# A two-pass mixture-of-experts kernel: the expert stage without its loop, a ring of eight tiles instead of five, and each gather issued ahead of a scatter

## The chip, the cores and the metric

The kernel runs on one core of a Trainium2 chip. The core's engines run at the same time and meet only at semaphores: TensorE (PE) multiplies, VectorE (DVE), ScalarE (ACT) and GpSimd (POOL) do elementwise work, and SyncE (SP) issues transfers and waits for them. GpSimd also issues the indirect transfers here. The metric is the time of one execution on the device, in microseconds (us).

## The reference, cut to what matters

Four layers are added one after the other to a stream of 4096 tokens of width 256, each on the layer-normed stream: banded attention, a mixture of experts, linear attention, and the same mixture of experts again (the same weights). The change touches only the mixture:

```python
logits = einsum('bsd,de->bse', x, Wg) + bg          # 8 experts
vals, idx = top_k(softmax(logits / 5.0), 2)         # 2 experts for each token
gates = mask / (sum(mask) + 1e-9)
h = gelu(einsum('bsd,edh->besh', x, W1) + b1)       # width 256 -> 512, per expert
out = einsum('besh,ehd->besd', h, W2) + b2          # 512 -> 256
y = einsum('bse,besd->bsd', gates, out)             # x + y goes on
```

## The kernel before

The program is a row of stages: attention, mixture 1, linear attention, mixture 2. A mixture has three stages. The first writes the normed rows to a table in DRAM and computes the logits. The second chooses two experts for each token and sorts the 8192 pairs of token and expert into `SLOT_TILES` = 71 tiles of 128 slots, each tile belonging to one expert. The third, `mixture_experts`, is the expert stage, and the only one that the change touches. It runs twice, once in each mixture; each run is called a pass here, and its tiles are counted from 0 to 70.

In the expert stage every engine walks over the tiles, in an order that is written out by hand, with a semaphore for each hand-over:

- GpSimd gathers the 128 rows of tile s from the table (`gather`, L1032, into a ring of buffers `xg`) and later adds the 128 result rows to the output in DRAM (`add`, L1039, a scatter that accumulates). A gather of tile s + RING waits until ScalarE has used the ring's buffer (`f_ys`), an add until the result is scaled (`f_ys`) and until SyncE has allowed it (`s_clear`).
- SyncE allows the add of tile s when earlier adds that may touch the same rows have landed (`free`, L1057 to L1061). Tiles of one expert hold different tokens, so their adds may overlap; at the first tile of another expert, and at the first tiles of a pass, the add before must have landed.
- TensorE transposes the gathered rows (`turn`, L1152), multiplies by W1 (`product` through `multiply`: L243, L245 and L248, three products of high and low parts), transposes the hidden rows (L1189) and multiplies by W2. Its order in step s is W1 of tile s, turn of tile s+1, W2 of tile s-1, transposes of h of tile s.
- ScalarE rounds the turned rows (L1075), applies GELU twice (L1088, L1089), and scales the result by the gate (L1096) into a ring `y_sc` of the same length.
- VectorE adds the biases (L1124, L1132) and forms the low parts (L1110 for x, L1138 for h).

GpSimd's and SyncE's code is written out for all 71 tiles. TensorE, ScalarE and VectorE go through `over_slots`: tiles 0 to 9 are written out, tiles 10 to 69 are six turns of a hardware loop with `TURN` = 10 tiles in its body, and tile 70 and the tail are written out again. So each of these three engines comes to a seam at tiles 10, 20, 30, 40, 50, 60 and 70: it enters the loop, starts another turn, or leaves it. The expert's number of a tile is read into a register (`value_load`, L1105 on VectorE and L1160 on TensorE). Inside a turn it is read one tile ahead; at the start of a turn nothing has been read ahead (`step.first`), and it is read there.

Of the kernel before, what the change touches and what calls it, by code (L numbers as in the profile page):

```python
# [41 lines left out]
RING = 5  # L42
TURN = 2 * RING
assert (SLOT_TILES - 1) % TURN == 0 and SLOT_TILES % 2 == 1
HEADS = 16
# [70 lines left out]
def _program(nc, ctx, x, w_qkv, bqkv_cols, b_qkv, ln_w, ln_b, wq_t, bq_cols, wk_t, b_k, wv_t, b_v, wo_t, b_o,  # L116
# [865 lines left out]
    def mixture_experts(n, total, w1_lo, w2_lo, b1_sb, b2_sb, idx, expert, order):  # L982

        with ExitStack() as c:
# [21 lines left out]
            def over_slots(eng, step):  # L1006


                def one(s, u):
                    step.first, step.last = u == 0, u == TURN - 1  # L1010
                    step.filled = s // RING if isinstance(s, int) else (TURN // RING) * i + u // RING
                    step.u, step.added = u, (TURN // 2) * (s // TURN if isinstance(s, int) else i) + (u - 1 - RING) // 2 + 1
# [14 lines left out]
            def _(pool):  # L1027
# [41 lines left out]
            def _(act):  # L1069
                def round_slots(s, r):  # L1070

                    act.wait_ge(f_xt, s + 1)
                    if not isinstance(s, int) or s >= 1:
                        act.wait_ge(f_h, s)
# [3 lines left out]
                def step(s, r):  # L1078
                    if not isinstance(s, int) or s >= 1:
                        e = act.value_load(expert[0:1, ds(s - 1, 1)], min_val=0, max_val=EXPERTS - 1)  # L1080
                    if not isinstance(s, int) or s < SLOT_TILES - 1:
                        round_slots(s + 1, (r + 1) % RING)
                    if not isinstance(s, int) or s < SLOT_TILES:
                        act.wait_ge(f_ht, s + 1)
                        if not isinstance(s, int) or s >= 1:
# [4 lines left out]
                    if not isinstance(s, int) or s >= 1:  # L1090
# [12 lines left out]
            def _(dve):  # L1103
# [539 lines left out]
```

## Time and profile before

| | us |
|---|---|
| median of 3 runs | 1088.32 |
| lowest, highest | 1086.97, 1089.26 |
| the profiled execution | 1090.38 |
| its span, from first to last instruction | 1088.3 |
| TensorE busy in the span | 897.7 (82%) |
| GpSimd busy in the span | 515.3 (47%) |
| VectorE, ScalarE busy in the span | 641.4 (59%), 431.6 (40%) |

The views are read in this order: first the busy time by stretch, which says which engine is full in the expert stage; then the timeline of one engine, in which a regular step shows as a constant distance between starts, and everything else as a deviation from it; then what ended the idle time in front of an instruction, in square brackets at the end of its row. "issue" there is time in which the engine waited for nothing that the profile shows.

### The profile page before, as it was taken

The page shows a single profiled execution, that of the slowest core. Times are in us where ns is not written, and L with a number is a line of the kernel's source. Part 1 is how long each engine was busy: PE and PEld are TensorE (multiplying, and loading weights), DVE is VectorE, ACT ScalarE, POOL GpSimd, SP SyncE. Part 2 cuts the span into 40 slices and gives each one's busy share as a digit, 9 for nine tenths or more (in the row PEclk, how much of TensorE's full clock was granted, in tenths as well). Part 3 has the DMA queues.
Part 4 walks back from the last instruction along what each step waited for, and adds up shares of the span by engine and source line. Part 5 has one row for each costly group of instructions (what it writes and reads, how often), then busy time and mean ns, then how long its engine had stood idle before and what let it go on. Part 6 is the DMA issues. An engine that isn't in the chain of part 4 may idle for free. (4 is left out here: it accounts for less than half of the span.)

```text
span 1088.3 us, 21799 instructions
## 1 busy us (share of the span) xinstructions
PE 897.7 (82%) x5432; PEld 757.3 (70%) x5433; DVE 641.4 (59%) x1646; ACT 431.6 (40%) x851; POOL 515.3 (47%) x353
## 2 busy tenths in 40 slices
PE   4798986184799999999918997985479999999995
PEld 3687875132589888888817776873137889888985
DVE  5667875538355555555537774774544555555553
ACT  2444441142245554545413332223314545455543
POOL 0656766200277777777621110000014777777764
PEclk9898997695699999999959999997759999999998
DMA  8534243399144444444343000137952444444443
GB/s 287 198 110 142 96 153 118 110 286 361 36 71 80 69 75 71 73 74 74 64 126 96 1 0 1 50 106 224 301 228 50 74 76 70 73 75 77 75 69 46
DMA packets 88896, 118.81 MB, mean 109 GB/s; under 512 B 15312, under 2 KB 75216, under 8 KB 88336
## 3 DMA queue, kind: packets, MB, share of 16 engines
q1 hardware_dynamic: 59056, 78.58, 21.4%
q0 software_dynamic: 27264, 37.82, 21.4%
q10 hardware_dynamic: 2528, 1.85, 0.7%
q8 instruction: 21, 0.34, 0.1%
q14 instruction: 27, 0.22, 0.1%
HBM read 71.00 MB, written 47.22 MB: 109 GB/s over the span
## 5 line engine op out<-in xcount | busy, mean ns | idle before, releaser
L1032 POOL DMA_INDIRECT m_xg<-row_table,m_idx x142 | 151.6, 1067 | 186.6 <-issue 113.8
L1138 DVE TENSOR_TENSOR m_ht_lo<-m_ht,m_ht_hi 128x512 fp32r<-128x512 f32 x142 | 98.5, 694 | 152.0 <-ACT m_ht L1089 152.0
L1088 ACT ACTIVATE m_ht_hi<-bank 128x512 fp32r<-128x512 f32 x142 | 84.9, 598 | 219.2 <-PE bank L1189 219.2
L1039 POOL DMA_INDIRECT out_x<-m_y_sc,m_idx x71 | 112.8, 1588 | 61.3 <-ACT m_y_sc L1096 35.2
L1039 POOL DMA_INDIRECT sum<-m_y_sc,m_idx x71 | 112.6, 1586 | 59.7 <-ACT m_y_sc L1096 32.4
L1124 DVE TENSOR_TENSOR m_h<-bank,m_b 128x512 f32<-128x512 f32 x142 | 97.3, 685 | 25.3 <-issue 18.8
L243 PE MATMUL bank<-w_hi,m_xt_hi 128*128 x284 | 102.6, 443 | 6.5 <-issue 5.1
L243 PE MATMUL bank<-w_hi,m_ht_hi 128*128 x568 | 103.2, 304 | 1.5 <-ACT m_ht_hi L1088 1.5
L1132 DVE TENSOR_TENSOR m_y<-bank,m_b 128x256 f32<-128x256 f32 x142 | 60.2, 424 | 55.4 <-PE bank L248 53.7
L248 PE MATMUL bank<-w_hi,m_ht_lo 128*128 x568 | 91.5, 284 | 0.0
L1189 PE MATMUL bank<-cst,m_h 128*128 128x128 f32 x568 | 86.9, 276 | 5.2 <-DVE m_h L1124 4.9
L245 PE MATMUL bank<-m_w_lo,m_ht_hi 128*128 x568 | 91.1, 283 | 0.0
L245 PE MATMUL bank<-m_w_lo,m_xt_hi 128*128 x284 | 89.8, 398 | 0.0
L248 PE MATMUL bank<-w_hi,m_xt_lo 128*128 x284 | 89.7, 398 | 0.0
L1089 ACT ACTIVATE m_ht<-bank 128x512 f32<-128x512 f32 x142 | 84.2, 593 | 0.0
L1075 ACT ACTIVATE m_xt_hi<-bank 128x256 fp32r<-128x256 f32 x142 | 54.5, 384 | 63.2 <-PE bank L1152 47.5
L243 PEld LDWEIGHTS bank<-w_hi,m_ht_hi 128*128 128x128 f32 x568 | 77.3, 189 | 2.6 <-issue 2.3
L248 PEld LDWEIGHTS bank<-w_hi,m_ht_lo 128*128 128x128 f32 x568 | 78.1, 191 | 0.4
L245 PEld LDWEIGHTS bank<-m_w_lo,m_ht_hi 128*128 128x128 f32 x568 | 77.9, 190 | 0.0
L1096 ACT ACTIVATE m_y_sc<-m_y,m_xg 128x256 f32<-128x256 f32 x142 | 72.4, 510 | 3.8 <-DVE m_y L1132 3.8
L1189 PEld LDWEIGHTS bank<-cst,m_h 128*128 128x128 f32 x568 | 64.4, 141 | 10.8 <-DVE m_h L1124 8.9
L1110 DVE TENSOR_TENSOR m_xt_lo<-bank,m_xt_hi 128x256 fp32r<-128x256 f32 x142 | 59.1, 416 | 12.6 <-ACT m_xt_hi L1075 12.5
(194 smaller groups left out, 1712.8 us busy)
## 6 DMA issues: line engine op xcount, KB each, us to landing
m_w_lo<-w_low SPq DMA_DIRECT2D x8, 2048.0 KB, 8.7
a_stage<-in_w SPq DMA_DIRECT2D x16, 512.0 KB, 5.6
w_low<-a_stage SPq DMA_DIRECT2D x16, 512.0 KB, 2.7
row_table<-m_rows_sb SPq DMA_DIRECT2D x16, 512.0 KB, 3.4
a_x_sb<-in_x SPq DMA_DIRECT2D x8, 512.0 KB, 6.9
sum<-a_x_sb SPq DMA_DIRECT2D x8, 512.0 KB, 4.5
m_x_in<-sum SPq DMA_DIRECT2D x8, 512.0 KB
m_b<-in_b SPq DMA_DIRECT2D x2, 2048.0 KB, 9.7
```

The lines of the kernel that those rows point to most:

```text
L243: pe.matmul(to, hi(k), w_hi(k), start=(k == 0), stop=False)
L245: pe.matmul(to, hi(k), w_lo(k), start=False, stop=False)
L248: mm = pe.matmul(to, lo(k), w_hi(k), start=False, stop=(k == chunks - 1))
L1032: pool.indirect_dma_start(xg[s % RING][:, :], None, table, bass.IndirectOffsetOnAxis(idx[:, s:s + 1], 0)).then_inc(s_g[s % RING], 16)
L1039: pool.indirect_dma_start(total, bass.IndirectOffsetOnAxis(idx[:, s:s + 1], 0), y_sc[s % RING][:, :], None, compute_op=ALU.add).then_inc(s ...
L1088: act.activation(ht_hi[:, :, :], in_bank, ACT.Gelu).then_inc(f_ghi, 1)
L1089: act.activation(ht[:, :, :], in_bank, ACT.Gelu).then_inc(f_gelu, 1)
L1096: act.activation(y_sc[q][:, :], y_sb[:, :], ACT.Copy, scale=xg[q][:, ds(e + D, 1)]).then_inc(f_ys, 1)
L1124: dve.tensor_tensor(h_sb[:, :], bank[1][:, :], b1_sb[:, ds(now, 1), :].rearrange("p a n -> p (a n)"), ALU.add).then_inc(f_hb, 1)
L1132: dve.tensor_tensor(y_sb[:, :], bank[3][:, 0:D], b2_sb[:, ds(before, 1), :].rearrange("p a n -> p (a n)"), ALU.add).then_inc(f_yb, 1)
L1138: dve.tensor_tensor(ht_lo[:, :, :], ht[:, :, :], ht_hi[:, :, :].bitcast(F32), ALU.subtract).then_inc(f_glo, 1)
L1189: mm = pe.transpose(bank[2][:, k * P:(k + 1) * P], h_sb[:, k * P:(k + 1) * P], ident)
```

## The change

RING goes from 5 to 8. The loop in `over_slots` goes: all 71 tiles (and the tail) are written out on TensorE, ScalarE and VectorE, and waits and numbers that were worked out from the loop's index become constants. GpSimd issues the gather of tile s + RING in front of the add of tile s, not behind it. The diff, cut to its core:

```diff
-RING = 5
-TURN = 2 * RING
-assert (SLOT_TILES - 1) % TURN == 0 and SLOT_TILES % 2 == 1
+RING = 8
+assert SLOT_TILES % 2 == 1
...
             def over_slots(eng, step):
-                def one(s, u):
-                    step.first, step.last = u == 0, u == TURN - 1
...
-                    step(s, u % RING)
-
-                for s in range(TURN):
-                    one(s, s)
-                with eng.Fori(1, (SLOT_TILES - 1) // TURN) as i:
-                    for u in range(TURN):
-                        one(TURN * i + u, u)
-                for u in range(2):
-                    one(SLOT_TILES - 1 + u, u)
+                def one(s):
+                    step(s, s % RING)
+
+                for s in range(SLOT_TILES + 1):
+                    one(s)
...
                 for s in range(SLOT_TILES):
-                    add(s)
                     if s + RING < SLOT_TILES:
                         gather(s + RING)
+                    add(s)
...
-                        if not isinstance(s, int) or s >= RING + 1:
-                            act.wait_ge(s_sum[(step.u - 1 - RING) % 2], 16 * step.added)
+                        if s >= RING + 1:
+                            act.wait_ge(s_sum[(s - 1 - RING) % 2], 16 * ((s - 1 - RING) // 2 + 1))
...
-                    if step.first or step.now is None:
-                        step.now = load(s) if not isinstance(s, int) or s < SLOT_TILES else None
-                        step.before = load(s - 1) if not isinstance(s, int) or s >= 1 else None
+                    if s == 0:
+                        step.now, step.before = load(0), None
...
-                        step.now = load(s + 1) if not step.last and (not isinstance(s, int) or s < SLOT_TILES - 1) else None
+                        step.now = load(s + 1) if s < SLOT_TILES - 1 else None
```

GpSimd's rows at the start of a pass, before (`xg` is a gathered tile, `y_sc` a scaled result, `sum_1` the output of mixture 1, `y_gated` the semaphore `f_ys`, `rows_free_to_add_to` the semaphore `s_clear`):

```order
L1032 DMA m1_xg3<-row_table,m1_idx 128x264
L1032 DMA m1_xg4<-row_table,m1_idx 128x264
L1039 DMA sum_1<-m1_y_sc0,m1_idx 5120x256 [waits m1_y_gated]
L1032 DMA m1_xg0<-row_table,m1_idx 128x264 [waits m1_y_gated]
L1039 DMA sum_1<-m1_y_sc1,m1_idx 5120x256 [waits m1_rows_free_to_add_to,m1_y_gated]
L1032 DMA m1_xg1<-row_table,m1_idx 128x264 [waits m1_y_gated]
```

And of the changed kernel, the same place:

```order
L1023 DMA m1_xg6<-row_table,m1_idx 128x264
L1023 DMA m1_xg7<-row_table,m1_idx 128x264
L1023 DMA m1_xg0<-row_table,m1_idx 128x264 [waits m1_y_gated]
L1030 DMA sum_1<-m1_y_sc0,m1_idx 5120x256 [waits m1_y_gated]
L1023 DMA m1_xg1<-row_table,m1_idx 128x264 [waits m1_y_gated]
L1030 DMA sum_1<-m1_y_sc1,m1_idx 5120x256 [waits m1_rows_free_to_add_to,m1_y_gated]
```

Three more gathers stand ahead of the first wait, and in each pair the gather now stands ahead of the add, with the same waits on each.

VectorE's rows at the seam between tile 9 and tile 10, before (`m1_h` is the hidden rows with their bias, `m1_expert` the table of expert numbers):

```order
L1132 TENSOR_TENSOR m1_y<-bank3,m1_b2 128x256
L1138 TENSOR_TENSOR m1_ht_lo<-m1_ht,m1_ht_hi 128x512 [waits m1_gelu]
L1017 UNCONDITIONAL_BRANCH
L1017 ISA
L1105 TENSOR_LOAD m1_expert
L1105 ISA x3
L1105 TENSOR_LOAD m1_expert
L1105 ISA x2
L1121 REGISTER_ALU
L1124 ISA [waits m1_h_t_psum,m1_h_psum]
L1124 TENSOR_TENSOR m1_h<-bank1,m1_b1 128x512
```

And of the changed kernel, the same place:

```order
L1122 TENSOR_TENSOR m1_y<-bank3,m1_b2 128x256
L1096 TENSOR_LOAD m1_expert
L1096 ISA x2
L1128 TENSOR_TENSOR m1_ht_lo<-m1_ht,m1_ht_hi 128x512 [waits m1_gelu]
L1114 ISA [waits m1_h_t_psum,m1_h_psum]
L1114 TENSOR_TENSOR m1_h<-bank1,m1_b1 128x512
```

The branch and two reads of the expert's number between the low part (L1138) and the bias (L1124) are gone, and one read stands ahead of the low part, where every other tile has it.

TensorE's rows at the same seam, before, between the transposes of h of tile 9 and the W1 product of tile 10:

```order
L1189 MATMUL bank2<-cst,m1_h 128x128 x3
L1017 UNCONDITIONAL_BRANCH
L1017 ISA
L1160 TENSOR_LOAD m1_expert
L1160 ISA x2
L1167 REGISTER_ALU
L243 ISA [waits m1_h_biased,m1_xt_hi_ready]
L243 MATMUL bank1<-w1_hi,m1_xt_hi 128x512
```

And of the changed kernel:

```order
L1150 TENSOR_LOAD m1_expert
L1150 ISA x2
L1176 MATMUL bank2<-cst,m1_h 128x128 [waits m1_gelu,m1_h_biased]
L1176 MATMUL bank2<-cst,m1_h 128x128 x3
L242 ISA [waits m1_h_biased,m1_xt_hi_ready]
L242 MATMUL bank1<-w1_hi,m1_xt_hi 128x512
```

Here too the branch is gone, and the read stands ahead of the transposes instead of behind them.

## Rows read from the trace of the kernel before

**Rows 1.** Busy us of PE, PEld, DVE, ACT, POOL; then clock, DMA share, GB/s.

```profile
366.00:402.00 36.00, 35.07 (x240) 31.54 (x239) 20.43 (x40) 18.64 (x40) 26.21 (x21) 1.00 0.45 74
```

**Rows 2.** TensorE's timeline, a regular step: start, duration, line, operation [idle before].

```profile
369.46 0.71 PE L243 MATMUL bank<-w_hi,m_xt_hi 128*128 x2
...
372.94 0.71 PE L243 MATMUL bank<-w_hi,m_xt_hi 128*128 x2
```

**Rows 3.** VectorE's timeline at the seam of tile 50, pass 1.

```profile
465.16 0.68 DVE L1124 TENSOR_TENSOR m_h<-bank,m_b 128x512 f32<-128x512 f32 x1
...
470.40 0.69 DVE L1124 TENSOR_TENSOR m_h<-bank,m_b 128x512 f32<-128x512 f32 x1 [1.66 <-issue]
...
473.57 0.68 DVE L1124 TENSOR_TENSOR m_h<-bank,m_b 128x512 f32<-128x512 f32 x1
```

**Rows 4.** TensorE's timeline at the same seam, transposes of h.

```profile
471.15 0.66 PE L1189 MATMUL bank<-cst,m_h 128*128 128x128 f32 x4 [0.46 <-DVE m_h L1124]
```

**Rows 5.** VectorE's timeline at the seam of tile 10, pass 1.

```profile
320.61 0.69 DVE L1124 TENSOR_TENSOR m_h<-bank,m_b 128x512 f32<-128x512 f32 x1
...
328.48 0.68 DVE L1124 TENSOR_TENSOR m_h<-bank,m_b 128x512 f32<-128x512 f32 x1
```

**Rows 6.** VectorE's timeline, tiles 0 and 70 of pass 1.

```profile
286.76 0.69 DVE L1124 TENSOR_TENSOR m_h<-bank,m_b 128x512 f32<-128x512 f32 x1 [2.76 <-PE bank L248]
...
542.26 0.69 DVE L1124 TENSOR_TENSOR m_h<-bank,m_b 128x512 f32<-128x512 f32 x1 [0.91 <-PE bank L248]
```

**Rows 7.** VectorE's timeline, tiles 0 and 70 of pass 2.

```profile
817.99 0.69 DVE L1124 TENSOR_TENSOR m_h<-bank,m_b 128x512 f32<-128x512 f32 x1 [2.77 <-PE bank L248]
...
1074.24 0.69 DVE L1124 TENSOR_TENSOR m_h<-bank,m_b 128x512 f32<-128x512 f32 x1 [0.92 <-issue]
```

**Rows 8.** VectorE's timeline, tiles 5 and 7 of pass 1.

```profile
304.86 0.68 DVE L1124 TENSOR_TENSOR m_h<-bank,m_b 128x512 f32<-128x512 f32 x1
...
313.64 0.69 DVE L1124 TENSOR_TENSOR m_h<-bank,m_b 128x512 f32<-128x512 f32 x1
```

**Rows 9.** VectorE's timeline, tiles 5, 8, 11 and 12 of pass 2.

```profile
835.45 0.68 DVE L1124 TENSOR_TENSOR m_h<-bank,m_b 128x512 f32<-128x512 f32 x1
...
848.70 0.69 DVE L1124 TENSOR_TENSOR m_h<-bank,m_b 128x512 f32<-128x512 f32 x1
...
860.06 0.68 DVE L1124 TENSOR_TENSOR m_h<-bank,m_b 128x512 f32<-128x512 f32 x1
...
864.05 0.68 DVE L1124 TENSOR_TENSOR m_h<-bank,m_b 128x512 f32<-128x512 f32 x1
```

**Rows 10.** GpSimd's timeline at the start of pass 1: adds 0, 1 and the gather of tile 7.

```profile
294.42 1.62 POOL L1039 DMA_INDIRECT sum<-m_y_sc,m_idx  x1 [8.79 <-ACT m_y_sc L1096]
...
299.11 1.59 POOL L1039 DMA_INDIRECT sum<-m_y_sc,m_idx  x1 [1.76 <-SPq L1064]
...
305.64 1.00 POOL L1032 DMA_INDIRECT m_xg<-row_table,m_idx  x1 [0.30 <-issue]
```

**Rows 11.** GpSimd's timeline, a regular pair and the pair of a new expert.

```profile
385.44 1.59 POOL L1039 DMA_INDIRECT sum<-m_y_sc,m_idx  x1 [0.61 <-ACT m_y_sc L1096]
387.33 0.99 POOL L1032 DMA_INDIRECT m_xg<-row_table,m_idx  x1 [0.30 <-issue]
390.11 1.59 POOL L1039 DMA_INDIRECT sum<-m_y_sc,m_idx  x1 [1.78 <-SPq L1061]
392.00 1.33 POOL L1032 DMA_INDIRECT m_xg<-row_table,m_idx  x1 [0.30 <-issue]
```

**Rows 12.** VectorE's timeline, the low part of h beside these.

```profile
384.80 0.69 DVE L1138 TENSOR_TENSOR m_ht_lo<-m_ht,m_ht_hi 128x512 fp32r<-128x512 f32 x1 [1.02 <-ACT m_ht L1089]
...
391.78 0.70 DVE L1138 TENSOR_TENSOR m_ht_lo<-m_ht,m_ht_hi 128x512 fp32r<-128x512 f32 x1 [1.02 <-ACT m_ht L1089]
```

**Rows 13.** DMA queue that fetches code in large packets, 294 to 360 us: packets, MB, share.

```profile
q8 instruction: 4, 0.07, 0.4%
```

**Rows 14.** The same from 402 to 545 us.

```profile
q8 instruction: 1, 0.02, 0.0%
```

More of the change, by code:

```diff
@@ L1072, in round_slots @@
                     act.wait_ge(f_xt, s + 1)
-                    if not isinstance(s, int) or s >= 1:
+                    if s >= 1:
                         act.wait_ge(f_h, s)
@@ L1078, in step @@
                 def step(s, r):
-                    if not isinstance(s, int) or s >= 1:
+                    if s >= 1:
                         e = act.value_load(expert[0:1, ds(s - 1, 1)], min_val=0, max_val=EXPERTS - 1)
-                    if not isinstance(s, int) or s < SLOT_TILES - 1:
+                    if s < SLOT_TILES - 1:
                         round_slots(s + 1, (r + 1) % RING)
-                    if not isinstance(s, int) or s < SLOT_TILES:
+                    if s < SLOT_TILES:
                         act.wait_ge(f_ht, s + 1)
-                        if not isinstance(s, int) or s >= 1:
+                        if s >= 1:
                             act.wait_ge(f_y, s)
@@ L1089, in step @@
                         act.activation(ht[:, :, :], in_bank, ACT.Gelu).then_inc(f_gelu, 1)
-                    if not isinstance(s, int) or s >= 1:
-                        if not isinstance(s, int) or s >= RING + 1:
-                            act.wait_ge(s_sum[(step.u - 1 - RING) % 2], 16 * step.added)
+                    if s >= 1:
+                        if s >= RING + 1:
+                            act.wait_ge(s_sum[(s - 1 - RING) % 2], 16 * ((s - 1 - RING) // 2 + 1))
                         q = (r - 1) % RING
@@ L1113, in step @@
                 def step(s, r):
[L1115 to L1117 removed]
+                    if s == 0:
+                        step.now, step.before = load(0), None
                     now, before = step.now, step.before
[L1119 removed]
+                    if s < SLOT_TILES:
                         dve.wait_ge(f_h, s + 1)
[L1122 removed]
+                        if s >= 1:
                             dve.wait_ge(f_ht, s)
                         dve.tensor_tensor(h_sb[:, :], bank[1][:, :], b1_sb[:, ds(now, 1), :].rearrange("p a n -> p (a n)"), ALU.add).then_inc(f_hb, 1)
[L1125 removed]
+                    if s < SLOT_TILES - 1:
                         left(s + 1)
[L1127 removed]
+                    if s >= 1:
                         dve.wait_ge(f_y, s)
[L1130 removed]
+                        if s >= 2:
                             dve.wait_ge(f_ys, s - 1)
                         dve.tensor_tensor(y_sb[:, :], bank[3][:, 0:D], b2_sb[:, ds(before, 1), :].rearrange("p a n -> p (a n)"), ALU.add).then_inc(f_yb, 1)
[L1133 removed]
+                    if s < SLOT_TILES:
                         step.before = now
[L1135 removed]
+                        step.now = load(s + 1) if s < SLOT_TILES - 1 else None
                         dve.wait_ge(f_gelu, s + 1)
@@ L1148, in turn @@
                     pe.wait_ge(s_g[r], 16 * filled)
-                    if not isinstance(s, int) or s >= 1:
+                    if s >= 1:
                         pe.wait_ge(f_xlo, s)
@@ L1162, in step @@
                 def step(s, r):
-                    static = isinstance(s, int)
-                    if not static or s < SLOT_TILES:
-                        if step.first or step.now is None:
-                            step.now = load(s)
+                    if s < SLOT_TILES:
+                        if s == 0:
+                            step.now = load(0)
                         pe.wait_ge(f_xhi, s + 1)
-                        if not static or s >= 1:
+                        if s >= 1:
                             pe.wait_ge(f_hb, s)
                         product(bank[1][:, :], xt_hi, xt_lo, w1_hi, w1_lo, step.now, KC, s, f_xlo, f_h)
-                    if not static or s < SLOT_TILES - 1:
-                        turn(s + 1, (r + 1) % RING, step.filled + (2 if r == RING - 1 else 1))
-                    if not static or s >= 1:
-                        if step.first or step.before is None:
-                            step.before = load(s - 1)
+                    if s < SLOT_TILES - 1:
+                        turn(s + 1, (r + 1) % RING, (s + 1) // RING + 1)
+                    if s >= 1:
                         pe.wait_ge(f_ghi, s)
-                        if not static or s >= 2:
+                        if s >= 2:
                             pe.wait_ge(f_yb, s - 1)
@@ L1182, in step @@
                     step.before = step.now
-                    step.now = load(s + 1) if not step.last and (not static or s < SLOT_TILES - 1) else None
-                    if not static or s < SLOT_TILES:
+                    step.now = load(s + 1) if s < SLOT_TILES - 1 else None
+                    if s < SLOT_TILES:
                         pe.wait_ge(f_hb, s + 1)
-                        if not static or s >= 1:
+                        if s >= 1:
                             pe.wait_ge(f_gelu, s)
```

8 lines of the change are left out of this document (removed).

## The prediction

> **What bounds the kernel now.** The change touches the expert stage alone, so I read only its two passes, in this order: busy time by stretch, the regular step on TensorE, and then whatever is not regular.
>
> In ten tiles of pass 1 TensorE is busy 35.07 of 36 us, VectorE 20.43, ScalarE 18.64 and GpSimd 26.21, at a granted clock of 1.00, the upper level [rows 1]. TensorE is full. A regular step, from one W1 product to the next, goes from 369.46 to 372.94 us with no idle time noted in it [rows 2]: 3.48 us. Over longer runs of regular steps I get 3.485, and I use that. It is the floor of this code, and the change does not touch what it is made of, for no product, transpose or elementwise operation is added or removed.
>
> So the question is how much of a pass is above the floor. VectorE's bias of h (L1124) is there once in a tile and is a good clock hand. In pass 1 it goes from 286.76 (tile 0) to 542.26 (tile 70) [rows 6]: 255.50 us for 70 steps; 70 x 3.485 = 243.95, so 11.55 are excess. In pass 2 it goes from 817.99 to 1074.24 [rows 7]: 256.25, an excess of 12.30. In all **23.85 us** are above the floor, and no edit of this kind can win more in these two stretches. Where they lie decides what it wins.
>
> **Removing the loop.** At the seam of tile 50 the bias is at 465.16, 470.40 and 473.57 [rows 3]: 8.41 us for two steps instead of 6.97, an excess of 1.44. VectorE stood 1.66 us for "issue" before the middle one, that is for nothing but its own instructions: the branch and the two reads of the expert's number. TensorE, which has a branch and a read of its own there, stood 0.46 us for VectorE's bias before its transposes [rows 4]. The seam of tile 10 costs 328.48 - 320.61 - 6.97 = 0.90 [rows 5]. These two are the cheapest and nearly the dearest of the 14 seams (7 in each pass). Summed the same way from the starts of L1124 around each, they make 8.57 in pass 1 and 8.58 in pass 2, **17.15 us**, all of it on the path, since TensorE stands meanwhile.
>
> What does a written-out tile cost in place of a looped one? Tiles 3 to 5 of each pass are written out already, and their steps are 3.48 or 3.49 too; so are those inside the loop. So the seams go whole, and nothing comes in their place, unless the longer code itself has a price. That price is the one thing the trace shows only in part. In the first 66 us of the pass, which hold the written-out tiles and the first filling of the loop, the queue that fetches code in large packets moves 4 of them [rows 13], and the steps between seams there that wait for no gather are at the floor. In 143 us of looping, with four seams in them, it moves 1 [rows 14]. So the looped code is not fetched again, and written out it will be: at the rate of rows 13 about one large packet in 16.5 us. The 100 looped tiles that change over (50 in a pass beyond the first turn) last 350 us, so some 21 fetches are added (and some small ones on the other queue). Below, the price is bounded by zero, or by a small gain, since constants replace some register arithmetic; a gain is excluded by the full TensorE. Above, it is bounded by a whole seam (1.44 us) for each fetch, 30 us. I take **zero**, for the row nearest to the new code is the written-out stretch itself, which fetches at that rate and stays at the floor; what hides a fetch is that the engine still has a long piece of code in front of it.
>
> The Trainium skill (Runtime: NRT & Kernel Launch, Instruction fetch mechanics) says that code is streamed in 16 KiB blocks with the next one fetched meanwhile, and that a taken branch to a target outside the held window has to fetch it first, which would make a loop pay at each turn. This trace does not bear the second part out: four seams went by with one packet [rows 14]. By the page a fetch would be a part of the seam's price and the written-out code would add none; by the rows the fetches are added, and the sum is the same as long as they are hidden.
>
> **Eight buffers, gather first.** At the start of a pass the adds are serial: add 1 starts 4.69 us after add 0, released by SyncE [rows 10], and the gather of a tile is queued behind them on GpSimd. So the gather of tile 7 is issued at 305.64 only [rows 10], and TensorE stands until its rows have landed. In steps: tiles 5 to 7 take 8.78 instead of 6.97 [rows 8], 1.81 lost; in pass 2 tiles 5 to 8 take 13.25 instead of 10.46 and tiles 11 to 12 take 3.99 instead of 3.49 [rows 9], 2.79 + 0.50 lost. Together **5.1 us**. With the change the gathers of tiles 5 to 7 stand before the first wait, and that of tile 8 takes the place of add 0 at 294.42, three and a half tiles further ahead of its use. After that each gather is eight tiles ahead, and the longest delay that a hold of the adds gives it (next paragraph) is far less. I take the 5.1 as gone whole.
>
> What is queued behind the gather now? The add, by one gather and one gap, 0.99 + 0.30 = 1.29 us [rows 11]. Nobody on TensorE waits for an add: ScalarE needs it when the ring of results comes round, now eight tiles (28 us) later, and SyncE for the next held add. A hold delays the add by about 1.2 us (1.78 of waiting instead of 0.61) [rows 11]. A pair costs 1.59 + 0.30 + 0.99 + 0.30 = 3.18 us, so 0.3 us in each step are free to win it back. The last eight tiles have no gather behind them, so an add needs 1.9 us in a step of 3.5 there, and the end of the pass finds GpSimd with nothing in arrears. Cost: zero.
>
> One thing speaks against putting the gather first. The gather at 392.00 took 1.33 us instead of 0.99 [rows 11]; it began 0.22 after VectorE's low part of h had begun at 391.78 [rows 12]. Other gathers that begin inside that instruction are long as well, and the adds are 1.59 everywhere. In a regular step GpSimd's first piece of a pair starts at 385.44, 0.64 after the low part at 384.80 and 0.05 before its end [rows 11, 12]. Now that piece is the gather: it may cost 0.05 more, which the free 0.3 covers. The Trainium skill (SBUF — State Buffer, Who interferes with whom) says that a VectorE instruction with two inputs in SBUF blocks a GpSimd instruction that reads SBUF until it is done; the low part is the one such instruction here, and the trace agrees. By that page a gather in the new place waits 0.05 us at most, and the sum is the same.
>
> **The sum.** 17.15 + 5.1 = 22.25 us. The profiled execution took 1090.38 (span 1088.3): 1090.38 - 22.25 = 1068.1. It lies 2.06 above the median of 1088.32; from the median it is **1066.1 us**. Of the 23.85 of excess 1.6 remain: 0.7 at the cold first steps and single steps that are 0.1 to 0.3 long for no cause that I can name. If these go as well, the time is 1064.5.
>
> **The rivals.**
> *A, the code does not come fast enough.* Place: TensorE, at each large fetch, all through both passes. For it: the fetches are new (about 21 large ones), and they share the DMA engines with gathers and adds that fill 45% of them [rows 1]. Against: the written-out stretch. If each costs a gap of 0.3 to 0.5 us, 6 to 10 us come back: 1072 to 1077. It decides the sign from 22.25 / 21 = 1.06 us each; at a whole seam each (1.44) the time is 1066.1 + 30 = 1096, slower than before.
> *B, the gathers are late all the same.* The serial adds at the start are still there, and each gather behind tile 8 follows an add. If the lateness only moves on to later tiles, the 5.1 us remain: 1071.2. For it: the holds and long gathers on GpSimd, whose free time is only 0.3 in a step, and which no longer gets the seams' 1.4 us to catch up. Against: the three additional tiles are 10.5 us, and two late adds at the start are 2.4.
> *C, the seam is only half the loop's.* If a part of the seams comes from something that has the same period of ten tiles, or the written-out code pays for the reads in another place (they stand now in front of the transposes and of the low part), half of 17.15 stays: 1074.7. Against: the written-out tiles have these reads in the same place and show no excess.
>
> **How the numbers follow.** My forecast, within 1063.5 and 1068.5: 0.77. B, 1069 to 1072: 0.07. C, about 1075: 0.04. A in part, 1072 to 1080: 0.08. A in full, over 1090: 0.03. About 1088, by several of them: 0.01. The range 1063 to 1072.5 holds the first two and a small part of A, about 0.85, and leaves the rest out. About 0.2% (2.2 us) is what a measurement of this kernel can tell from no change: faster by more than that 0.95, within it 0.02, slower 0.03.
>
> **What would show it.** In the changed kernel the steps of VectorE's bias of h should be 3.49 at tiles 10, 20 to 70 as everywhere, without an "issue" of 1 us in front; a pass from tile 0 to tile 70 should take 245 us. TensorE should wait for a gather only before tile 0. The code queues should show 25 or more large packets more in all; if steps lengthen beside them, it is A. GpSimd's gathers should be 0.99 to 1.05 in the regular step. If TensorE waits for gathers of tiles 9 to 14, it is B. The prediction is wrong, too, if the regular step itself is no longer 3.485.

## The result: faster by 16 us, six less than forecast

| | before | changed |
|---|---|---|
| median, us | 1087.64 (4 runs) | 1071.56 (4 runs) |
| lowest to highest | 1085.33 to 1089.26 | 1070.43 to 1079.65 |
| profiled execution; its span | 1090.38; 1088.3 | 1070.43; 1068.6 |

The ratio is 0.9866, with a 95% interval from 0.982 to 0.9911. The forecast was 1066.1 us, a ratio of 0.9796. The sign was right; 22.2 us were forecast and 16.1 came. As a time, 1071.56 lies just inside the range of 1063 to 1072.5. As a ratio, 0.9866, it lies just above the range's upper end, 1072.5 / 1088.32 = 0.9855.

The profile after, read in the same order as before. TensorE is now full in ten tiles of pass 1 without a gap (busy time of PE, PEld, DVE, ACT, POOL; clock, DMA share, GB/s):

```profile
360.00:396.00 36.00, 36.00 (x254) 32.85 (x252) 21.77 (x43) 19.18 (x42) 28.37 (x22) 1.00 0.48 78
```

It answers to [rows 1]: 36.00 of 36 us instead of 35.07. VectorE's bias of h at tiles 0 and 70 of each pass, from VectorE's timeline (L1114 is now its line):

```profile
280.44 0.69 DVE L1114 TENSOR_TENSOR m_h<-bank,m_b 128x512 f32<-128x512 f32 x1 [2.76 <-PE bank L247]
...
523.80 0.68 DVE L1114 TENSOR_TENSOR m_h<-bank,m_b 128x512 f32<-128x512 f32 x1
...
807.19 0.69 DVE L1114 TENSOR_TENSOR m_h<-bank,m_b 128x512 f32<-128x512 f32 x1 [2.77 <-PE bank L247]
...
1051.34 0.68 DVE L1114 TENSOR_TENSOR m_h<-bank,m_b 128x512 f32<-128x512 f32 x1
```

A pass takes 243.36 and 244.15 us, where [rows 6] and [rows 7] gave 255.50 and 256.25. That is 24.24 us less in the two, more than the 22.25 forecast, and a little more than the whole excess over 70 x 3.485 us, although the first steps of a pass are still long (3.74 us in pass 1, 3.84 and 3.70 in pass 2). The other 68 steps average 3.475 and 3.480 us, so the prediction's 3.485 was a little high as a floor. The seam of tile 50, [rows 3], now reads:

```profile
450.79 0.69 DVE L1114 TENSOR_TENSOR m_h<-bank,m_b 128x512 f32<-128x512 f32 x1
...
454.27 0.68 DVE L1114 TENSOR_TENSOR m_h<-bank,m_b 128x512 f32<-128x512 f32 x1
...
457.87 0.69 DVE L1114 TENSOR_TENSOR m_h<-bank,m_b 128x512 f32<-128x512 f32 x1
```

7.08 us for two steps instead of 8.41, and no "issue". What ended TensorE's waits in front of the turn (L1142 now, from that line's own view: total, times):

```profile
  DMA m_xg<-row_table,m_idx: 20.7, 4
```

Before it was 29.1 us in 16 waits. The four that remain are those before the first tile of each pass, counted once for the weight load and once for the product. The code queues (packets, MB, share):

```profile
q8 instruction: 47, 0.77, 0.3%
q14 instruction: 44, 0.36, 0.1%
```

26 large packets more than the 21 of before, and the pass is at its floor beside them.

So in the two passes the 22.25 us of the prediction's sum came, and 2 us more. The loss is at the end of each pass. GpSimd's timeline at the end of pass 2, and ScalarE's for the last result:

```profile
1039.76 1.57 POOL L1030 DMA_INDIRECT out_x<-m_y_sc,m_idx  x1 [2.96 <-SPq L1052]
1041.63 1.55 POOL L1030 DMA_INDIRECT out_x<-m_y_sc,m_idx  x1 [0.30 <-issue]
1044.96 1.55 POOL L1030 DMA_INDIRECT out_x<-m_y_sc,m_idx  x1 [1.78 <-SPq L1052]
1047.16 1.55 POOL L1030 DMA_INDIRECT out_x<-m_y_sc,m_idx  x1 [0.64 <-issue]
1050.09 1.55 POOL L1030 DMA_INDIRECT out_x<-m_y_sc,m_idx  x1 [1.38 <-SPq L1052]
1054.63 1.55 POOL L1030 DMA_INDIRECT out_x<-m_y_sc,m_idx  x1 [2.99 <-SPq L1052]
1056.49 1.55 POOL L1030 DMA_INDIRECT out_x<-m_y_sc,m_idx  x1 [0.30 <-issue]
1059.77 1.55 POOL L1030 DMA_INDIRECT out_x<-m_y_sc,m_idx  x1 [1.72 <-SPq L1052]
```

```profile
1056.24 0.51 ACT L1087 ACTIVATE m_y_sc<-m_y,m_xg 128x256 f32<-128x256 f32 x1 [1.89 <-DVE m_y L1122]
```

The last result is ready at 1056.75, and its add starts at 1059.77, 3.02 us later. In the kernel before the same two rows are 0.27 us apart:

```profile
1079.04 0.51 ACT L1096 ACTIVATE m_y_sc<-m_y,m_xg 128x256 f32<-128x256 f32 x1 [1.88 <-DVE m_y L1132]
```

```profile
1079.82 1.55 POOL L1039 DMA_INDIRECT out_x<-m_y_sc,m_idx  x1 [0.84 <-ACT m_y_sc L1096]
```

In pass 1 the last add is 3.47 us behind, before 0.27. Together 5.95 us are given back, and the two expert stages, each measured from its first gather to its last add, go from 268.42 and 269.02 us to 259.58 and 259.78: 18.1 us. The stages that the change does not touch differ as well. In these two profiles they came out 1.6 us shorter in sum, 6.4 less before the first gather and 4.4 more between the last add of pass 1 and the first gather of pass 2.

### The profile page after: what moved, and what is told of

It is laid out like the page before. It is cut to its first block and busy times, and to the rows that moved or that the text cites. A ratio compares the mean times of both kernels' runs of the same rounds, so it can differ in the third digit from the quotient of the medians.

```text
span 1068.6 us, 20770 instructions
## 1 busy us (share of the span) xinstructions
PE 890.7 (83%) x5432; PEld 758.0 (71%) x5432; DVE 637.4 (60%) x1645; ACT 431.6 (40%) x850; POOL 525.6 (49%) x353
## 5 line engine op out<-in xcount | busy, mean ns | idle before, releaser
L1023 POOL DMA_INDIRECT m_xg<-row_table,m_idx x142 | 160.4, 1129 | 194.9 <-issue 107.7
L1128 DVE TENSOR_TENSOR m_ht_lo<-m_ht,m_ht_hi 128x512 fp32r<-128x512 f32 x142 | 98.3, 692 | 147.2 <-ACT m_ht L1080 147.2
L1114 DVE TENSOR_TENSOR m_h<-bank,m_b 128x512 f32<-128x512 f32 x142 | 97.0, 683 | 5.7 <-PE bank L247 5.5
```

Source lines behind the costliest of these rows:

```text
L1023: pool.indirect_dma_start(xg[s % RING][:, :], None, table, bass.IndirectOffsetOnAxis(idx[:, s:s + 1], 0)).then_inc(s_g[s % RING], 16)
L1114: dve.tensor_tensor(h_sb[:, :], bank[1][:, :], b1_sb[:, ds(now, 1), :].rearrange("p a n -> p (a n)"), ALU.add).then_inc(f_hb, 1)
L1128: dve.tensor_tensor(ht_lo[:, :, :], ht[:, :, :], ht_hi[:, :, :].bitcast(F32), ALU.subtract).then_inc(f_glo, 1)
```

## The experiments

Two theories were set against each other for the late adds. **The collision**: GpSimd's gather, when it begins inside VectorE's low part of h, takes 1.27 us instead of 0.99, and since the gather then begins at the same place in the next step, GpSimd runs at exactly TensorE's pace and never catches up. **The order**: an add is late simply because a gather stands in front of it. For each run I took from the timelines how late each add starts after its result (the lag), the gathers longer than 1.1 us, and the stretches below; where two numbers stand, they are pass 1 and pass 2.

| kernel | bias, tile 0 to 70 | expert stage | lag of the last add | long gathers of 142 | median; ratio (interval) |
|---|---|---|---|---|---|
| before | 255.5, 256.3 | 268.4, 269.0 | 0.3, 0.3 | 34 | 1087.64 |
| changed | 243.4, 244.2 | 259.6, 259.8 | 3.5, 3.0 | 71 | 1071.56; 0.9866 (0.982 to 0.9911) |
| changed, once more | 244.3, 244.1 | 260.8, 260.1 | 3.7, 3.4 | 63 | 1073.39; 0.986 (0.9806 to 0.9914) |
| add first, ring 8, no loop | 243.8, 243.6 | 257.5, 258.9 | 0.9, 2.7 | 70 | 1067.75; 0.9812 (0.9795 to 0.9829) |
| changed, GELU in PSUM | 243.9, 244.0 | 257.4, 257.6 | 0.7, 0.9 | 1 | 1066.63; 0.981 (0.9781 to 0.9839) |
| the same, add first | 244.1, 244.0 | 258.5, 257.4 | 1.6, 0.7 | 1 | 1068.63; 0.9791 (0.9751 to 0.9832) |
| no loop, ring 5, add first | 252.8, 252.1 | 267.3, 265.4 | 1.9, 0.7 | 38 | 1080.83; 0.9926 (0.9897 to 0.9956) |
| the same, GELU in PSUM | 246.9, 252.2 | 261.3, 265.6 | 1.6, 0.8 | 1 | 1078.34; 0.9892 (0.9857 to 0.9927) |
| loop, ring 7, add first | 248.4, 248.4 | 261.3, 261.2 | 0.3, 0.3 | 52 | 1075.07; 0.9879 (0.9833 to 0.9925) |
| loop, ring 5, gather first | 252.8, 254.0 | 265.8, 266.8 | 0.3, 0.3 | 4 | 1086.84; 0.9975 (0.995 to 1.0001) |

### The add in front of the gather again

```diff
                 for s in range(SLOT_TILES):
-                    if s + RING < SLOT_TILES:
-                        gather(s + RING)
                     add(s)
+                    if s + RING < SLOT_TILES:
+                        gather(s + RING)
```

> The changed kernel with one edit undone: the add of tile s stands in front of the gather of tile s+8 again; loop gone, ring 8. The open loss is the end of a pass: the last add starts 3.0 us after its result is ready, where it was 0.3 us before the change. Theory 1 (collision): GpSimd falls behind because a gather that begins inside VectorE's low part of h takes 1.27 us instead of 0.99, which holds GpSimd at 3.48 us a tile and never lets it catch up; with the add first the regular gather stands elsewhere, the nearest such place is only 1.2 us late instead of 3.1, so the last add starts within 1.5 us of its result and an expert stage (first gather to last add) takes 257 to 258.5 us instead of 259.7; time about 1067 us. Theory 2 (order alone): the add is late because a gather stands in front of it; without that, 257 us, and gathers of 0.99 us throughout. They part at the gathers: theory 1 still sees many of 1.27 us, theory 2 does not need them.

Pass 1 came out as the collision had it: the adds settle at a lag of 1.50 us, the last one at 0.92. Pass 2 did not: there two late adds at the start brought the lag to 3.7 us, a third one came while it was still 3.4, it then settled at 4.97 us, and the last add was 2.65 late, nearly as in the changed kernel. With 70 long gathers against 71 the order alone does not explain it, for without a gather in front an add was still late by a whole step. What the two passes show is that there is more than one resting place, 3.47 us (one step) apart, and that the start of the pass decides in which one GpSimd ends up.

### One input of the low part in PSUM

This is the run that tells the theories apart. It leaves the order as changed and takes away only VectorE's second input from SBUF:

```diff
-                        act.activation(ht[:, :, :], in_bank, ACT.Gelu).then_inc(f_gelu, 1)
+                        act.activation(bank[4][:, :].rearrange("p (c n) -> p c n", c=HC), in_bank, ACT.Gelu).then_inc(f_gelu, 1)
...
-                        dve.tensor_tensor(ht_lo[:, :, :], ht[:, :, :], ht_hi[:, :, :].bitcast(F32), ALU.subtract).then_inc(f_glo, 1)
+                        dve.tensor_tensor(ht_lo[:, :, :], bank[4][:, :].rearrange("p (c n) -> p c n", c=HC), ht_hi[:, :, :].bitcast(F32), ALU.subtract).then_inc(f_glo, 1)
```

> The changed kernel, gather first and ring 8, with one edit: ScalarE's second GELU writes to a free bank of PSUM, not to SBUF, so VectorE's low part of h reads one input from PSUM and only one from SBUF. All else as it was. Theory 1 (a gather waits while VectorE reads two inputs from SBUF): all gathers 0.95 to 1.0 us, GpSimd catches up after each held add, the last add starts under 1 us after its result, expert stage 257 us instead of 259.7, time about 1066 us. Theory 2 (order of gather and add): gathers and tail as in the changed kernel, 3.0 us late, 259.7 us, time about 1071 us. If the low part itself becomes longer by more than 0.1 us, that could lengthen the step of 3.485, which would be a cost of the edit and not of either theory.

The gather's line in the changed kernel, and then in this one (duration in ns, min/median/max):

```profile
L1023 POOL DMA_INDIRECT m_xg<-row_table,m_idx x142: 942/1083/1404, 273.1 to 1033.6; - x142
```

```profile
L1023 POOL DMA_INDIRECT m_xg<-row_table,m_idx x142: 940/988/1167, 275.0 to 1029.0; - x142
```

In the changed kernel the pattern of the late state is this, GpSimd first, then VectorE's low part (L1128) beside it:

```profile
502.60 1.28 POOL L1023 DMA_INDIRECT m_xg<-row_table,m_idx  x1 [0.30 <-issue]
504.19 1.59 POOL L1030 DMA_INDIRECT sum<-m_y_sc,m_idx  x1 [0.30 <-issue]
506.08 1.28 POOL L1023 DMA_INDIRECT m_xg<-row_table,m_idx  x1 [0.30 <-issue]
```

```profile
502.32 0.69 DVE L1128 TENSOR_TENSOR m_ht_lo<-m_ht,m_ht_hi 128x512 fp32r<-128x512 f32 x1 [1.02 <-ACT m_ht L1080]
```

The gather begins 0.28 us after the low part and takes 1.28; with 0.30 + 1.59 + 0.30 for the add and the gaps the next gather begins 3.48 us after it, which is the step of TensorE: the 0.3 us per step in which GpSimd was to catch up is gone, and it rests at a lag of 4.98. In the PSUM version a regular step looks like this:

```profile
449.57 0.99 POOL L1023 DMA_INDIRECT m_xg<-row_table,m_idx  x1 [0.68 <-ACT m_y_sc L1087]
...
453.06 0.99 POOL L1023 DMA_INDIRECT m_xg<-row_table,m_idx  x1 [0.37 <-ACT m_y_sc L1087]
```

```profile
448.92 0.69 DVE L1128 TENSOR_TENSOR m_ht_lo<-bank,m_ht_hi 128x512 fp32r<-128x512 f32 x1 [1.11 <-ACT bank L1080]
```

0.99 us, GpSimd waits for its result again, and the lag falls after each held add by 0.3 us a step, to 1.57, which is one gather and two gaps: what the order costs by itself. The low part stayed at 0.692 us. These gathers begin 0.65 us into the low part, a place where they are short in the changed kernel as well, and no gather of this run began between 0.1 and 0.45 us into it. Four adds did, and took 1.59 us, where the seven of the changed kernel took 1.71 to 1.90. Gathers at that place come in the next run. The last adds are 0.74 and 0.86 late, the stages 257.4 and 257.6 us, the median 1066.6. The collision theory had 257 us and about 1066, the order theory 259.7 and 1071. That the collision makes the adds late is shown: one operand was moved, and the gathers, the lag and the stage followed.

### Both at once

```diff
                 for s in range(SLOT_TILES):
-                    if s + RING < SLOT_TILES:
-                        gather(s + RING)
                     add(s)
+                    if s + RING < SLOT_TILES:
+                        gather(s + RING)
...
(the two lines of the GELU as above)
```

> Loop gone, ring 8, the second GELU in PSUM, and the add in front of the gather. Collision theory: no gather of more than 1.1 us; with the add first the regular lag of an add is 0.28 us instead of 1.57, a held add is caught up in four tiles, and the last add starts within 0.5 us of its result in both passes. Expert stage 256.9 us in both, time 1065 to 1067 us: the fastest of all. If the lag after a hold stays at a level above 0.28 although no gather is long, the theory that the collision alone keeps GpSimd late is wrong.

The regular lag is 0.28 us as expected, a single held add is caught up in four or five tiles, and one gather is long, the first of all (1.17 us, as in every run here). Fifteen gathers began 0.1 to 0.45 us into the low part and took 0.99 or 1.00 us; the 69 of the changed kernel that began there took 1.13 to 1.40. One of the fifteen, and the low part beside it:

```profile
414.47 0.99 POOL L1023 DMA_INDIRECT m_xg<-row_table,m_idx  x1 [0.30 <-issue]
```

```profile
414.25 0.69 DVE L1128 TENSOR_TENSOR m_ht_lo<-bank,m_ht_hi 128x512 fp32r<-128x512 f32 x1 [1.02 <-ACT bank L1080]
```

So it is the place of the operand that makes a gather long there, and not the place of the gather.

The end missed: 1.60 and 0.73 us instead of under 0.5, stages of 258.5 and 257.4 us instead of 256.9, and a time of 1068.6 instead of 1065 to 1067. The add in front of the last one had no lag (0.28), so this is not arrears. It is SyncE's rule, `free`: add 70 also waits until add 68 has landed. The rows of the version with the gather first show it at the end of pass 2:

```profile
1051.05 1.55 POOL L1030 DMA_INDIRECT out_x<-m_y_sc,m_idx  x1 [3.06 <-SPq L1052]
1053.16 1.55 POOL L1030 DMA_INDIRECT out_x<-m_y_sc,m_idx  x1 [0.56 <-ACT m_y_sc L1087]
1056.13 1.55 POOL L1030 DMA_INDIRECT out_x<-m_y_sc,m_idx  x1 [1.42 <-SPq L1052]
```

Add 68 is held for add 67, add 70 for add 68, 5.08 us after it. In the kernel before the two are 5.41 us apart because the last result comes later (the seam of tile 70), and the rule costs nothing. So some 0.7 us a pass is a new wait that neither order of GpSimd's work removed.

The other 0.9 us of pass 1 is of another kind. There add 70 starts 5.86 us after add 68, and between the two the code queue moved a large packet, 2.0 us after add 68 was issued (queue, packets, MB, share; 527.2 to 532 us):

```profile
q8 instruction: 1, 0.02, 1.6%
```

In pass 2 it moved none there, and the distance is 5.00 us. The two kernels with five buffers and no loop repeat this: 1.88 and 1.59 us at the end of pass 1, with a large packet 2.1 and 2.0 us after add 68, and 0.72 and 0.75 at the end of pass 2, without one.

By its median this version (1068.6) cannot be told from the two others at 1066.6 and 1067.8; their intervals overlap.

### The loop alone, with five buffers

The edit stands against the changed kernel; against the kernel before, the loop is gone and nothing else.

```diff
-RING = 8
+RING = 5
...
-                    if s + RING < SLOT_TILES:
-                        gather(s + RING)
                     add(s)
+                    if s + RING < SLOT_TILES:
+                        gather(s + RING)
```

> The kernel before with the loop written out and nothing else: ring of 5, add first. The prediction priced this at 17.15 us for the two passes. Theory 1 and 2 both: no step at tiles 10, 20 to 70 is over 3.6 us, a pass from the bias of tile 0 to that of tile 70 takes 247 us (before: 255.5 and 256.3), TensorE still waits for gathers at tiles 6 to 8. With no seams to catch up in, theory 1 has GpSimd in arrears for longer, with a ring of only 5: TensorE may wait for a gather at further tiles (up to 2 us each), and the time is 1071 to 1074 us. Without such arrears 1071.

The seams are gone: none of the steps at tiles 20 to 70 has its 1.2 us more. But a pass shrinks only by 2.7 and 4.2 us, 6.8 together, where the prediction had 17.15 for this. What ended the waits in front of the turn:

```profile
  DMA m_xg<-row_table,m_idx: 45.5, 34
```

45.5 us in 34 waits, where it was 29.1 in 16. The expected 1071 to 1074 was too low by 7 or more; the further waits that I had allowed for were many more than I had thought.

With five buffers a regular gather is issued 4.5 us before TensorE turns its tile and lands after 2.8, so it has 1.7 us to spare. Two things use that up. The first is GpSimd's arrears: after held adds the next gathers come 1 to 2.5 us later, and there are no seams any more during which GpSimd could go on while TensorE stood. The waits at tiles 6, 7, 21, 29 and 43 of pass 2 are of this kind alone: their gathers were issued 2.7 to 2.9 us before the turn. The second is a slow landing beside a code packet. The longest wait, for tile 49 of pass 1, shows it; here are the gather, TensorE's turn, the gather's landing and the code queue in between (450.85 to 456.12 us):

```profile
450.85 1.28 POOL L1023 DMA_INDIRECT m_xg<-row_table,m_idx  x1 [0.30 <-issue]
...
456.12 0.44 PE L1142 MATMUL bank<-cst,m_xg 128*128 128x128 f32 x2 [1.69 <-DMA m_xg<-row_table,m_idx]
```

```profile
DMA to landing us min/median/max: 5.2/5.2/5.2
```

```profile
q8 instruction: 1, 0.02, 1.1%
```

Such a packet was moved between issue and turn for all four waits of pass 1 (tiles 7, 26, 49 and 68) and for three of the eight of pass 2 (12, 31 and 54). It is so throughout: in the thirteen profiles the landing of 1318 gathers is on record. Of the 937 without a code packet starting in between, the slowest landed after 3.33 us; 111 took more than 3.4 us, up to 5.3, and every one of them had a code packet in between, 98 of them a large one. In the five profiles with the loop there are 13 such slow gathers among 368, in the eight without it 98 among 950. So the longer code does have a price, on the gathers. That the packet itself holds the gather's transfers up is the plain reading, but no run took the packets away by themselves.

```diff
(the two lines of the GELU as above, on top of this kernel)
```

> Loop gone, ring of 5, add first, and the second GELU in PSUM. Without the last edit the same kernel took 252.8 and 252.1 us from the bias of tile 0 to that of tile 70, with TensorE waiting for gathers at five to seven tiles after the start (steps of 3.8 to 5.6 us). If it is the collision of the gather with VectorE's low part that keeps GpSimd late there, this run has hardly a gather over 1.1 us, waits for gathers only at tiles 5 to 8 and, smaller than 1 us, right after held adds; a pass takes 247 to 250 us and the time is 2 to 6 us under the 1080.8 of that kernel. If it is simply the ring that is too short for one held add, the steps stay long at the same tiles and the time stays at 1080 us.

Half and half. Pass 1 is 6 us shorter (246.9), with one step above 4 us besides the start; in pass 2 nothing changed (252.2, steps of 4.5 to 4.8 at tiles 12, 21, 29, 31 and 54). In pass 1 the collision and the code packets had made the waits together: the gathers of tiles 26, 49 and 68 had been issued about 1 us late, behind long ones, and landed late as well. Without the long gathers the slow landings are still there, up to 4.4 us, and almost all fit into the 4.5 us. In pass 2 the gathers of tiles 21 and 29 were issued 2.9 and 2.8 us before their turn, behind two held adds in a row, which the ring is too short for, whatever a gather takes; those of tiles 12, 31 and 54 were issued 3.9 to 4.5 us before it and had a large code packet in between. The medians differ by 2.5 us, and their intervals overlap.

### The ring alone, and the order alone

Both edits stand against the kernel before. With RING 7 a turn of the loop has 14 tiles, so a pass has five seams.

```diff
-RING = 5
+RING = 7
```

> The kernel before with one edit, RING 7 (so 14 tiles in a turn of the loop, 5 seams in a pass instead of 7; 8 does not divide the tiles); loop kept, add first. It prices the ring by itself. The waits for gathers at tiles 6 to 8 go (about 2.5 us a pass) and two seams of about 1.2 us: an expert stage takes 263 to 264.5 us instead of 268.4 to 269.0, time about 1077 us. By the prediction's addition (loop and ring independent) the ring and two seams are worth 5.1 + 4.9 = 10 us; if they depend on each other, as the run without the loop and with five buffers suggests (6.2 us where 17 were priced), the ring is worth no more than this while the seams are there, since the seams themselves let GpSimd catch up.

The stages were 261.3 and 261.2 us, two to three less than expected, and the time 1075.1. What ended the waits in front of the turn:

```profile
  DMA m_xg<-row_table,m_idx: 20.8, 4
```

All waits for gathers but the first are gone. The rest of the pass above the floor (4.5 us) is the five seams: summed as in the prediction they make 5.7 and 5.6 us, 0.9 for the first, 1.0 for the last and 1.3 on average for the others, and the other steps lie a little under 3.485. So most of the 0.1 to 0.3 us that I had put down as nameless single steps go with the ring too. The last add is 0.27 late although 52 gathers were long, because the seams let GpSimd catch up.

```diff
 # in the kernel before: ring 5, loop kept
                 for s in range(SLOT_TILES):
-                    add(s)
                     if s + RING < SLOT_TILES:
                         gather(s + RING)
+                    add(s)
```

> The kernel before with one edit: the gather of tile s+5 in front of the add of tile s; ring 5 and loop kept. The first five gathers are the same; gather 5 goes out 1.9 us earlier than before and each of the next is no longer behind the held add of its own pair, only behind the one before. So the waits at tiles 6 to 8 shrink from 1.8 and 3.3 us to 0 to 1.5; an expert stage takes 266 to 268 us instead of 268.4 and 269.0, time 1084 to 1087 us. The adds come later by one gather (1.3 us), which shows at the end only if GpSimd is held at its late phase there: by the collision theory the last add may be 0.3 to 3 us behind its result, by the seams' help nearer to 0.3.

265.8 and 266.8 us, within a quarter us of what was expected: the order brings 2 to 3 us a stage there. The waits at tiles 6 and 7 are gone, and one of 0.4 us at tile 8 of pass 2 is left, so the 5.1 us of late gathers go almost as well by the order alone as by the ring alone. Whether the order would also carry five buffers without the loop was not run. In pass 1 the adds rested at a lag of 3.40 us, and 33 of them took more than 1.65 us, up to 2.05: an add that begins inside the low part is lengthened too. The prediction had called adds 1.59 everywhere; its own trace had one of 1.66, begun 0.5 us into the low part. The time, 1086.8 us, cannot be told from before.

### The same kernels again: what the untouched stages do

> The kernel before once more, unchanged, for its profile alone: how much the untouched stages differ from one execution to the next. In the two profiles so far the stretch up to the first gather took 279.4 us (before) and 273.1 us (after), and the one between the last add of pass 1 and the first gather of pass 2 took 263.0 and 267.3 us. If these are differences between executions, this run shows other values again, some us away from 279.4 and 263.0, while its two expert stages (first gather to last add) stay within 1 us of 268.4 and 269.0. If they are effects of the changed code, it shows 279.4 and 263.0 again.

> The kernel before, unchanged, a third profile, for the untouched stretch between the last add of pass 1 and the first gather of pass 2: 263.0 and 263.3 us so far. If that stretch differs by chance (it was 263.0 to 267.6 in the kernels with a loop and 263.5 to 267.8 in those without), it can come out anywhere from 263 to 268; if it is tied to the code of the expert stage, near 263.

> The changed kernel once more, unchanged. Expert stages (first gather to last add) 259.6 and 259.8 us again, the last adds 3 to 3.5 us after their result, time 1070 to 1073 us. The stretch between the last add of pass 1 and the first gather of pass 2, which no edit touches, took 263.0 and 263.3 us in two profiles of the kernel before and 267.3 in the changed one: if that is chance it may come out at 263 to 265 here, if it belongs to the changed kernel it stays near 267.

> The changed kernel, unchanged, a third profile, for the same stretch: 267.3 and 265.3 us so far. By chance: anywhere from 263 to 268. Tied to the changed stage: 265 to 267.5. Expert stages 259.6 to 260.8 us, last adds 3.0 to 3.7 us behind their result.

The expert stages repeat: 268.4 and 269.0, 269.0 and 268.8, 267.9 and 269.5 us before; 259.6 and 259.8, 260.8 and 260.1, 260.5 and 259.3 changed. The last adds of the changed kernel were 3.0 to 3.7 us late in all six passes. The stretch between the passes took 263.0, 263.3 and 264.8 us before, and 267.3, 265.3 and 264.1 changed, so the value that stood out in the first profile did not return. Over the three profiles of each, the two stages together went from 537.5 to 520.0 us on average, 17.5 us. These windows, from the first and the third profile of the changed kernel, hold the same 996 products (busy time of PE, PEld, DVE, ACT, POOL; clock, DMA share, GB/s):

```profile
532.66:799.99 267.33, 198.08 (x996) 152.62 (x996) 168.34 (x550) 73.05 (x128) 24.47 (x15) 0.83 0.34 113
```

```profile
540.95:805.02 264.07, 193.77 (x996) 149.49 (x996) 168.06 (x550) 73.09 (x128) 24.44 (x14) 0.85 0.35 114
```

The difference of 3.3 us stands in the busy time of TensorE and its weight loads (4.3 and 3.1 us), and not in that of the three other engines, at a mean granted clock of 0.83 against 0.85. The first of the untouched stretches, up to the first gather, took 273.1 to 280.4 us in one and the same kernel. So an execution can move by several us in stages that nobody touched, and the stages' own lengths are the sharper measure.

## Why the prediction was wrong

**The bound and the floor** were right. TensorE is full, the regular step stays at 3.475 to 3.48 us, and a written-out tile costs what a looped one does.

**The seams** were right in size, 17.15 us, but as a term of a sum only because the ring came with them: alone, with five buffers, the loop's removal is worth 6.8 us in the passes.

**The gathers' lateness** was 5.1 in the sum. It went whole. The 2 us by which the passes beat the forecast (24.24 measured, 22.25 forecast) are single long steps that the prediction left standing, and a floor about 0.01 us a step too high. The serial adds were only part of its cause: the gathers of tile 7 in pass 1 and tile 8 in pass 2 of the kernel before also had a large code packet between issue and turn.

**The price of longer code** was taken as zero, and on TensorE, with eight buffers, it is: 26 more large packets, and no step behind the first two longer than 3.61 us. Rival A, a gap at each fetch on TensorE, is out. But its argument that the fetches share the DMA engines with gathers and adds was right where a transfer has no buffers to spare: with five buffers, and at the last adds. In the changed kernel add 68 of pass 1 starts 4.99 us after add 67, which a large packet accompanied, and 4.54 after it in pass 2. That the one packet of four turns [rows 14] shows a loop that was not fetched again is read rightly. It does not speak against the sentence of the Trainium skill (Runtime: NRT & Kernel Launch, Instruction fetch mechanics) that the prediction cites, which is about branch targets outside the held window. Rival B is out as it was put, for TensorE waits for no gather behind tile 0. Rival C is out, for no seam remains.

**GpSimd's arrears are the step that failed.** The prediction said of the later add: "Cost: zero", with 0.3 us free in each step, eight last tiles in which an add needs 1.9 us, and "the end of the pass finds GpSimd with nothing in arrears". It measured 5.95 us. Three things work together in it, of which the first is shown by an experiment and the two others are read from rows:
- It saw the collision and priced it for the regular place of the gather only, 0.05 us. It did not ask where the gather stands once it is late. Half the gathers were long, and the free 0.3 us was eaten each time exactly where it was needed. With the collision taken away 4.9 of the 5.95 us came back (last adds 0.74 and 0.86 late instead of 3.47 and 3.02).
- In the kernel before the seams let GpSimd catch up seven times in a pass; with the loop and seven buffers the last adds are 0.27 and 0.28 us late in spite of 52 long gathers. The prediction names this under rival B, as a danger for gathers, and not for the adds, which have no ring in front of the end of the pass.
- In the last eight tiles adds are not free to run at 1.9 us each, for each also waits until the second add before it has landed. The rows above are 1.9 to 4.5 us apart, and where this wait decides, 5.0 to 5.5 us for two adds. With the collision gone, 1.06 of the 5.95 us stayed: this wait alone.

The rest of the miss is no step of it. By the stages 18.1 us were won, which from the median of 1088.32 would be 1070.2; the four runs gave 1071.56 and four others 1073.39, and the untouched stages move by more than that difference.

**The luck in it.** The measured 1071.56 falls on rival B's 1069 to 1072 (chance 0.07), but by no gather that TensorE waited for. And the sum was short by 2 us in the passes, which hid a third of the 5.95.

**The range** ended at 1072.5 because no case in it held a late end of the pass, although its parts (holds, a wait for landing, the collision) were all in the rows. With that as a rival, at 6 us, the range would have reached further up.

## What to carry to other kernels

When a change removes stalls of the bound engine, ask which helper used those stalls to catch up, and work out its arrears at the end of the stage, where no buffer hides them. A helper that is 10% faster than the bound is not safe if one of its instructions collides with another engine's at a fixed place in the step: it locks to the pace of the bound there. Longer code is not free because the engines keep their pace: look also at the transfers that run beside its fetches, and at what they have to spare. And two edits that remove stalls of different kinds are not two terms of a sum when one kind was covering the other.

## What the runs showed of the hardware

A GpSimd indirect DMA that began within VectorE's two-input operation on SBUF lasted until about 0.9 us after that operation's end (1.27 us instead of 0.99 when it began 0.28 us in), the accumulating one until 1.5 us after it (1.87 instead of 1.59). One that had begun 0.2 to 0.9 us before the operation was not lengthened (0.98 to 1.00 us for the gathers of the kernel before). With one of the two inputs in PSUM the same operation took the same 0.69 us and the long gathers fell from 71 to 1, the first of pass 1. The Trainium skill (SBUF — State Buffer, Who interferes with whom) says that a VectorE instruction with two inputs in SBUF contends with a GpSimd instruction that reads SBUF; these runs bear it out, for the time that GpSimd spends on issuing an indirect DMA. What I had not expected is what it does over many steps: resting lags of 1.50, 3.39 and 4.97 us that hold for ten tiles and more. A gather that landed after 2.8 us otherwise took up to 5.3 us when a code packet was moved meanwhile, and never more than 3.33 us when none was.
